# One transfer of indices issued ahead of three memsets on GpSimd, in an eight-core gated cross-attention block

## The chip, the cores and the metric

The kernel runs on the 8 NeuronCores of one Trainium2 chip. Each core takes 2 of the 16 batches and all of the weights; nothing is exchanged between cores. Each core has five engines with an instruction stream of their own: TensorE (PE, its weight loads apart as PEld), VectorE (DVE), ScalarE (ACT), GpSimd (POOL) and SyncE (SP). Transfers are issued by SP, ACT and POOL and run on the core's 16 DMA engines. The metric is the device time of the slowest core in microseconds.

## The reference, cut to what matters

```python
x = x + tanh(g_xattn[0]) * L0_xattn(layernorm(x), ctx, mask, mask, Wq, bq, Wk, bk, Wv, bv)   # 16 heads of 8
x = x + tanh(g_ffn[0])   * L0_ffn(layernorm(x), w_r, b_r, w1, b1, w2, b2)                    # top-64-of-128 routed gelu MLP
x = x + tanh(g_xattn[1]) * L1_xattn(layernorm(x), ctx, ctx, gamma)                           # 8 heads of 16
x = x + tanh(g_ffn[1])   * L1_ffn(layernorm(x), lut, gate_idx, up_idx, down_idx)             # silu MLP

# L1_ffn: every weight is an index into a table of 16 values
gate, up = x @ lut[gate_idx].T, x @ lut[up_idx].T          # 688 x 256 indices each
return (silu(gate) * up) @ lut[down_idx].T                 # 256 x 688 indices
```

Here x is 16 x 128 x 256 in float32, and the layer norm runs over the last axis.

## The kernel before, in words

Each engine's work is a list of steps in `ORDER`, one list per engine, written out by hand; an engine runs its list from left to right, and semaphores alone tie the lists together. A step is written `name.batch.number` (or `name.chunk.number`).

The weights of the last MLP don't exist in memory: they are looked up on the chip. The indices come in nine chunks (`idx.0.0` to `idx.8.0`, L989), each 128 partitions by up to 2048 numbers in bf16, into a ring of three buffers. Per chunk four masks are made (`mask.c.k`: three by VectorE at L411, one by ScalarE at L415), and TensorE multiplies each mask by a small table (`lut.c.k`) into one PSUM bank; ScalarE copies the result into the weights (`place`). The table is made by VectorE in the step `table.0.0` (L861 to L879). Chunks 0 and 1 are consumed inside layer 0's attention.

The start of a core goes like this. SP issues the transfers of the masks' rows, the context, x, the tables, layer 1's first keys, and then the large weights of the first MLP (L443); ACT issues `first`, the projections' weights and the identity (L684). GpSimd clears three small buffers (`clear`, L998 to L1000), then the 128 x 2048 tile of the values V (`zeros.0.1`, L1008), then the placement tile place0 in two halves (`blank.0.0`, L1023 and L1024), and issues chunks 0, 1 and 2 of the indices. ScalarE waits for the blanks and for `first`, and copies the identity into place0 (`spread`, L698), then spreads the mask row (L689). TensorE projects the context into keys (which VectorE takes in `ktake`, L825) and into values. VectorE computes the layer norm of x: statistics (L797 to L801), a power on GpSimd (L996), and the scaling (L814). TensorE then projects the queries and, with matmuls against place0 (`selk0`, `selq0`), selects the heads' rows into strips. From there VectorE builds the table, makes the first mask `mask.0.0`, and reduces the first maxima (`max0`, L887). The order of VectorE there is:

```python
... scale.1.0 table.0.0 mask.0.0 max0.0.0 max0.0.1 shift0.0.0 qrest.1.0 ...
```

TensorE's order at that place is `max0.0.0`, then `selk0.1.1`, `max0.0.1`, and then `lut.0.0`, which reads the first mask. All of TensorE's matmuls are issued by one helper at L453.

The steps that the change touches issue or clear these:

```python
def load_indices(c):
    pool.dma_start(idx16[:, c % INDEX_RING, ...], a["indices"][:, ...]).then_inc(indices_loaded[c], 16)
# zeros.0.1: nc.gpsimd.memset(V[0][...], 0.0)          blank.0.0: two memsets of place0, 128 x 1024 each
```

Of the kernel before, what the change touches and what calls it, by code (L numbers as in the profile page):

```python
# [118 lines left out]
def program(engine):  # L119

    for step in ORDER[engine].split():
# [44 lines left out]
        place.6.0 mask.8.3 place.7.0 place.8.0 tanh.0.0 tanh.0.1 tanh.0.2 tanh.0.3 tanh.0.4 takex3.1.0 tanh.0.5 tanh.1.0 tanh.1.1 tanh.1.2 tanh.1.3  # L166
        tanh.1.4 tanh.1.5""",
    "pool": """
        clear.0.0 zeros.0.1 blank.0.0 idx.0.0 idx.1.0 idx.2.0 krest.0.0 pow.0.0 relus.0.0 ones.0.0 pow.1.0 krest.1.0 zeros.0.0 blank.1.0 idx.3.0
        idx.4.0 pow.0.1 zeros.0.2 bias.0.0 idx.5.0 pow.1.1 bias.1.0 pow.0.2 pow.1.2 idx.6.0 idx.7.0 idx.8.0 pow.0.3 pow.1.3""",  # L170
    "sp": """
        negs.0.0 mrow2.0.0 ctx.0.0 x.0.0 tables.0.0 k1.0.0 shifted.0.0 w1.0.0 w2.0.0 later.0.0 v1.0.0 k1.1.0""",
# [965 lines left out]
```

## Time and profile before

| | |
|---|---|
| time of the kernel, median of 2 runs | 131.8 us (131.53 to 132.07) |
| the profiled execution's own time | 131.23 us |
| span of its slowest core (core 1) | 129.1 us; the eight cores 127.0 to 129.1 |
| busy share on core 1 | PE 92%, PEld 62%, DVE 73%, ACT 60%, POOL 17% |
| the chain that ended last, by engine | PE 67%, DMA 9%, DVE 9%, issue 6%, ACT 4%, POOL 3% |
| its largest DMA part | idx<-in_indices, 9% |
| moved by DMA | 9.56 MB; POOL's queue (q0) 4.26 MB, SP's (q1) 4.82, ACT's (q10) 0.27 |

The span runs from the first to the last instruction of a core; the device time is some 2 us longer. The shares of busy time are means over the span. The chain of waits is followed back from the last instruction, at each step to what released it; a transfer in it counts from its issue to its landing. In the rows below, a value in square brackets is the time that an engine stood idle just before an instruction, and what ended it. DMA queues are named by numbers: q0 is GpSimd's, q1 SP's, q10 ACT's.

### The profile page before, as it was taken

Reading aid. Unit: us, or ns where it says so; the run is one execution under the profiler, and the core shown is the slowest. Engines: PE = TensorE matmul, PEld = TensorE weight load, DVE = VectorE, ACT = ScalarE, POOL = GpSimd, SP = SyncE. Lnnn points to the kernel's source line nnn. Section 1 sums busy time; section 2 is a strip of 40 time slices with the busy share of each in tenths; the row PEclk is TensorE's granted clock in tenths of the full one; section 3 lists DMA queues with packets and bytes.
Section 4 is the critical chain, followed back from the end, with each engine's and each line's share of the span. In section 5 each row is a group of like instructions: output and inputs, shape, how many; then the busy total and the mean of one; then the engine's idle time right before and its main releaser. Section 6 shows DMA issues by size and latency. Waiting matters only on the chain.

```text
span 129.1 us, 3522 instructions; the slowest of 8 cores (127.0 to 129.1 us)
## 1 busy us (share of the span) xinstructions
PE 119.1 (92%) x1370; PEld 80.0 (62%) x1370; DVE 94.0 (73%) x204; ACT 77.5 (60%) x143; POOL 22.5 (17%) x47
## 2 busy tenths in 40 slices
PE   6969959998999999999999999999999978999991
PEld 4459628445546455568699775665565424899970
DVE  2377589779898899589695299959995794385621
ACT  4438872583697657856973616669399687524210
POOL 8968000100001003044144001100100200010000
PEclk9999975699999999999999999999999999999999
DMA  3999999996006300003400000530540610000011
GB/s 88 219 224 203 196 204 208 338 275 147 8 0 105 62 0 5 0 5 31 80 5 0 0 0 0 94 76 5 74 89 5 105 22 0 5 0 3 0 41 41
DMA packets 4519, 9.56 MB, mean 74 GB/s; under 512 B 660, under 2 KB 2454, under 8 KB 4504
## 3 DMA queue, kind: packets, MB, share of 16 engines
q0 software_dynamic: 1296, 4.26, 20.6%
q1 hardware_dynamic: 3064, 4.82, 12.5%
q10 hardware_dynamic: 144, 0.27, 0.9%
q8 instruction: 11, 0.18, 0.6%
q14 instruction: 4, 0.03, 0.1%
HBM read 13.34 MB, written 0.26 MB: 105 GB/s over the span
## 4 chain that ended last, share of the span: by engine, by line
PE 67%; DMA 9%; DVE 9%; issue 6%; ACT 4%; POOL 3%; ACTq 0%; DVEq 0%; POOLq 0%
PE psum L453 49%; PE od L453 17%; DMA idx<-in_indices 9%; DVE mx L887 3%; POOL V L1008 1%; ACT masks L415 1%; DVE masks L411 1%; ACT L773 1%; ACT P L755 1%; DVE x L960 1%; POOL place L1023 1%; POOL place L1024 1%; DVE xn L814 1%; DVE mxw L904 1%; DVE stat L797 1%
## 5 line engine op out<-in xcount | busy, mean ns | idle before, releaser
L887 DVE TENSOR_REDUCE mx<-psum 128x4 f32<-128x1024 f32 x24 | 28.8, 1221 | 6.6 <-PE psum L453 6.6
L755 ACT ACTIVATE P<-psum 128x1024 f32<-128x1024 f32 x24 | 23.6, 1023 | 11.8 <-PE psum L453 11.4
L453 PE MATMUL psum<-masks,table 128*32 128x512 bf16 (+2 forms) x432 | 25.3, 369 | 3.1 <-DVE masks L411 1.6
L415 ACT ACTIVATE masks<-idx,relu_bias 128x2048 bf16<-128x2048 bf16 (+2 forms) x9 | 16.5, 1835 | 5.1 <-PE psum L453 5.1
L411 DVE TENSOR_SCALAR masks<-idx,tables 128x2048 bf16<-128x2048 bf16 (+2 forms) x27 | 17.9, 696 | 1.5 <-DMA idx<-in_indices 1.5
L453 PEld LDWEIGHTS psum<-masks,table 128*32 128x32 bf16 x432 | 10.6, 97 | 12.7 <-issue 5.9
L989 POOL DMA_DIRECT2D idx<-in_indices x9 | 5.3, 587 | 43.0 <-ACT masks L415 32.7
L453 PE MATMUL od<-P,V 128*32 128x256 f32 x192 | 12.8, 384 | 0.0
L453 PE MATMUL od<-P,ones 128*32 128x256 f32 x192 | 12.6, 380 | 0.0
L453 PE MATMUL psum<-KT,QT 26*128 26x256 f32 (+1 forms) x96 | 11.2, 332 | 0.7 <-ACT P L755 0.2
L996 POOL TENSOR_TENSOR rstd<-rstd,mhalf 128x1 f32<-128x1 f32 x8 | 4.9, 614 | 39.0 <-DVE rstd L801 39.0
L719 ACT CAST QT<-psum 128x256 fp32r<-128x256 f32 x16 | 5.8, 383 | 9.3 <-PE psum L453 9.2
L453 PEld LDWEIGHTS psum<-KT,QT 26*128 26x128 f32 (+1 forms) x96 | 7.4, 194 | 5.4 <-issue 4.7
L453 PE MATMUL psum<-QT,KT 28*128 28x256 f32 (+1 forms) x96 | 8.9, 324 | 0.0
L453 PEld LDWEIGHTS psum<-QT,KT 28*128 28x128 f32 (+1 forms) x96 | 5.9, 189 | 4.6 <-issue 3.3
L453 PE MATMUL psum<-w,h 128*128 128x256 f32 x32 | 8.2, 388 | 0.2 <-ACT h L773 0.2
L453 PEld LDWEIGHTS od<-P,ones 128*32 128x32 f32 x192 | 5.9, 110 | 4.0
L453 PE MATMUL psum<-xT,w 128*128 128x128 f32 x64 | 7.9, 276 | 0.0
L453 PEld LDWEIGHTS psum<-xT,w 128*128 128x128 f32 x64 | 7.6, 192 | 0.4 <-issue 0.3
L453 PEld LDWEIGHTS od<-P,V 128*32 128x32 f32 x192 | 5.2, 109 | 3.7 <-issue 0.2
L773 ACT ACTIVATE h<-psum,later 128x128 f32<-128x128 f32 x16 | 4.9, 373 | 3.5 <-PE psum L453 3.5
L912 DVE RECIPROCAL recip<-od 128x256 f32<-128x256 f32 x4 | 7.0, 1751 | 0.0
(137 smaller groups left out, 197.1 us busy)
## 6 DMA issues: line engine op xcount, KB each, us to landing
idx<-in_indices POOLq DMA_DIRECT2D x6, 512.0 KB, 7.7
w<-in_L_ffn_w SPq DMA_DIRECT2D x2, 1024.0 KB, 17.3
k_raw<-in_k SPq DMA_DIRECT2D x2, 512.0 KB, 11.5
idx<-in_indices POOLq DMA_DIRECT2D x2, 352.0 KB, 11.3
V<-in_v SPq DMA_DIRECT2D x1, 512.0 KB, 16.9
idx<-in_indices POOLq DMA_DIRECT2D x1, 384.0 KB, 4.7
later<-in_later SPq DMA_DIRECT2D x1, 325.0 KB, 22.6
first<-in_first ACTq DMA_DIRECT2D x1, 261.0 KB, 3.0
```

The source lines that it names most:

```text
L411: engine.tensor_scalar(to, source, entry[:, k:k + 1], None, ALU.is_equal).then_inc(index_masks_ready["dve"], 1)
L415: engine.activation(to, source, ACT.Relu, bias=relu_bias[:, j:j + 1], scale=(-1.0, 1.0)[j]).then_inc(index_masks_ready["act"], 1)
L453: return nc.tensor.matmul(o, l, r, start=start, stop=stop, skip_group_check=True)
L719: nc.scalar.copy(QT[i][:, b, k, :], bank(f"turn{i}", b, k)[:, 0:T]).then_inc(shift_in_place[i][b], 1)
L755: nc.scalar.activation(P[:, slot:slot + PAIR, :, :].rearrange("p u s t -> p u (s t)"), score_banks(name, b, k), ACT.Exp, scale=L.scale).th ...
L773: nc.scalar.activation(h[:, b, k, :], bank("up0", b, k)[:, 128 * f:128 * f + 128], ACT.Gelu_apprx_tanh, bias=b1[:, k:k + 1]).then_inc(gelu ...
L797: nc.vector.bn_stats(stat[:, i, b, :], x[:, b, :]).then_inc(norm_steps[i][b], 1)
L814: nc.vector.tensor_scalar(xn[k][:, b, :], x[:, b, :], *two).then_inc(norm_steps[k][b], 2)
L887: nc.vector.tensor_reduce(mx[i][:, b, :, PAIR * k:PAIR * k + PAIR].rearrange("p s u -> p u s"), score_banks(name, b, k).rearrange("p u (s ...
L912: nc.vector.reciprocal(recip[:, b, :], od[:, T:2 * T]).then_inc(s, 1)
L989: pool.dma_start(idx16[:, c % INDEX_RING, 0:IDX0[c + 1] - IDX0[c]], a["indices"][:, IDX0[c]:IDX0[c + 1]]).then_inc(indices_loaded[c], 16)
L996: nc.gpsimd.tensor_tensor(rstd[:, k, b:b + 1], rstd[:, k, b:b + 1], mhalf[:, :], ALU.pow).then_inc(norm_steps[k][b], 1)
```

## The change

In GpSimd's list the step `idx.0.0`, the issue of the first chunk, moves ahead of the clearing of the values' tile and of the two placement blanks. No other list and no code changes.

```diff
     "pool": """
-        clear.0.0 zeros.0.1 blank.0.0 idx.0.0 idx.1.0 idx.2.0 krest.0.0 pow.0.0 relus.0.0 ones.0.0 pow.1.0 krest.1.0 zeros.0.0 blank.1.0 idx.3.0
+        clear.0.0 idx.0.0 zeros.0.1 blank.0.0 idx.1.0 idx.2.0 krest.0.0 pow.0.0 relus.0.0 ones.0.0 pow.1.0 krest.1.0 zeros.0.0 blank.1.0 idx.3.0
         idx.4.0 pow.0.1 zeros.0.2 bias.0.0 idx.5.0 pow.1.1 bias.1.0 pow.0.2 pow.1.2 idx.6.0 idx.7.0 idx.8.0 pow.0.3 pow.1.3""",
```

On GpSimd at the program's start, the instructions stand as follows, with - for before and + for now (V is the values' tile, place the placement tile, shifted and mhalf two small constants):

```order
@@ -8,8 +8,9 @@
 L999 MEMSET shifted 128x16
 L1000 MEMSET mhalf 128x1
+L989 DMA idx<-in_indices 128x2048
 L1008 MEMSET V 128x2048
 L1023 MEMSET place 128x1024
 L1024 MEMSET place 128x1024
-L989 DMA idx<-in_indices 128x2048 x2
+L989 DMA idx<-in_indices 128x2048
 L989 DMA idx<-in_indices 128x1408
 L1042 ISA
```

One of the two full chunks moved up past three memsets; the other and the shorter third chunk stay where they were.

On SP at the program's start, the queue whose transfers run beside it, the instructions are these, before and now (mrow is the mask's row, k_raw layer 1's first keys, w the first MLP's weights):

```order
L443 DMA negs<-in_negs 2x130
L443 DMA mrow<-in_mrow 2x512
L443 DMA ctx<-in_ctx 128x2x256
L443 DMA xin<-in_x 128x2x256
L443 DMA tables<-in_tables 128x40
L443 DMA k_raw<-in_k 128x1024
L440 DMA shifted<-in_tables 96x4 [waits shifts_cleared]
```

Nothing moved on SP; the chunk of indices is now issued while SP stands at the first of these rows, and was issued after the last of them.

## Rows read from the trace of the kernel before

**Rows 1.** The cores: span, and mean granted clock of TensorE.
```profile
core 1: 129.1 us, clock 0.974
...
core 3: 127.2 us, clock 1.000
core 4: 127.2 us, clock 0.997
...
core 7: 127.9 us, clock 1.000
```

**Rows 2.** The chain of waits, core 1: start us, us, what.
```profile
4.47 12.04 DMA idx<-in_indices
```

**Rows 3.** VectorE in order of time, core 1: start us, us, instruction.
```profile
6.81 0.42 DVE L797 BATCH_NORM_STATS2 stat<-xin 128x6 f32<-128x256 f32 x1
...
14.55 0.56 DVE L879 TENSOR_TENSOR table<-tables,pieces 128x384 bf16<-128x384 f32 x1
16.61 0.75 DVE L411 TENSOR_SCALAR masks<-idx,tables 128x2048 bf16<-128x2048 bf16 x1 [1.50 <-DMA idx<-in_indices]
```

**Rows 4.** VectorE in order of time, core 3.
```profile
7.62 0.42 DVE L797 BATCH_NORM_STATS2 stat<-xin 128x6 f32<-128x256 f32 x1
...
15.84 0.75 DVE L411 TENSOR_SCALAR masks<-idx,tables 128x2048 bf16<-128x2048 bf16 x1
```

**Rows 5.** VectorE in order of time, core 4.
```profile
7.79 0.43 DVE L797 BATCH_NORM_STATS2 stat<-xin 128x6 f32<-128x256 f32 x1
```

**Rows 6.** x: SP's timeline on core 3, then issues (us to landing), cores 3, 4.
```profile
1.92 0.47 SPq L443 DMA_DIRECT2D xin<-in_x  x1
...
xin<-in_x SPq DMA_DIRECT2D x1, 256.0 KB, 5.0
...
xin<-in_x SPq DMA_DIRECT2D x1, 256.0 KB, 5.9
```

**Rows 7.** Queues' packets, MB, share; core 1, us 4:16, 8:9, 17:18, 60:61.
```profile
DMA packets 1251, 2.51 MB, mean 209 GB/s; under 512 B 396, under 2 KB 726, under 8 KB 1251
...
q0 software_dynamic: 5, 0.02, 10.1%
...
q0 software_dynamic: 33, 0.14, 78.8%
q1 hardware_dynamic: 35, 0.04, 13.9%
...
q0 software_dynamic: 22, 0.06, 83.7%
```

**Rows 8.** GpSimd in order of time, core 1.
```profile
0.94 1.79 POOL L1008 MEMSET V<- 128x2048 f32 x1
...
4.47 1.76 POOL L989 DMA_DIRECT2D idx<-in_indices  x3
...
58.85 0.62 POOL L989 DMA_DIRECT2D idx<-in_indices  x1
```

**Rows 9.** ScalarE in order of time, core 1.
```profile
4.61 1.09 ACT L698 CAST place<-first 128x128 fp32r<-128x128 f32 x5 [1.99 <-POOL place L1024]
```

**Rows 10.** Core 1 by stretches: busy us (count) of five engines, PEclk, DMA share, GB/s.
```profile
18.00:20.00 2.00, 2.00 (x15) 0.76 (x8) 1.93 (x5) 0.58 (x1) 0.00 (x0) 0.50 1.09 198
```

**Rows 11.** TensorE in order of time: core 3, then two rows of core 1.
```profile
10.36 0.67 PE L453 MATMUL psum<-xn,first 128*128 128x256 f32 x2
...
13.17 0.36 PE L453 MATMUL psum<-qh,place 128*128 128x256 f32 x1
...
14.08 0.28 PE L453 MATMUL psum<-ql,place 128*128 128x256 f32 x1
...
14.90 0.50 PE L453 MATMUL psum<-KT,QT 26*128 26x256 f32 x4
...
20.77 0.56 PE L453 MATMUL psum<-qh,place 128*128 128x256 f32 x1
...
22.41 0.41 PE L453 MATMUL psum<-ql,place 128*128 128x256 f32 x1
```

## The prediction, made before the changed kernel ran

> **What bounds the kernel now.** I read the spans of the eight cores first, then the chain of waits of the slowest one, then its VectorE rows beside those of an undisturbed core, and last the DMA queues. The time is that of the slowest core: core 1 with 129.1 us and a mean granted clock of 0.974, against 127.2 us on cores 3 and 4 at 1.000 and 0.997 [rows 1]. On core 1 the chain of the first 17 us is GpSimd's clearing, and then one transfer: chunk 0 of the indices, issued at 4.47 us and 12.04 us under way [rows 2]. VectorE builds the table up to 14.55 + 0.56 = 15.11 us and then stands 1.50 us for that chunk, so its first mask starts at 16.61 [rows 3]. In VectorE's order all maxima of layer 0 stand behind this mask, and TensorE's next work is the lookup that reads it.
>
> On core 3 the picture is different: the first mask starts at 15.84 us, and no wait is named at it [rows 4]. There the indices are just in time, and the row that sets the mask is the first batch-norm statistic at 7.62 us: from it to the mask is 15.84 - 7.62 = 8.22 us of VectorE's own chain. Core 4's statistic is at 7.79 [rows 5]. So the wait for chunk 0 is what core 1 loses, but it isn't a wait of every core, and **what stands just behind it is the arrival of x**: SP issues it at 1.92 us, and it lands at 1.92 + 5.0 = 6.9 on core 3 and 1.92 + 5.9 = 7.8 on core 4 [rows 6].
>
> The wait on core 1 costs a second time. TensorE had nothing to do while the mask was late, and after that its granted clock stands at 0.50, the 1.2 GHz level [rows 10]. Core 1's mask is 16.61 - 15.84 = 0.77 us behind core 3's, but its end is 1.9 us behind; so about 1.1 us is an estimate of what the slow stretch costs.
>
> **The change, part by part.** (a) GpSimd issues chunk 0 at about 0.95 us, where the clearing of V starts now, instead of 4.47 [rows 8]: 3.5 us earlier. One issue takes 1.76 / 3 = 0.59 us of GpSimd [rows 8]. (b) The clearing of V and the two blanks move back by this 0.59 us; chunks 1 and 2 are issued when they are now, since the sum of the work ahead of them is the same. (c) ScalarE's five copies into the blanks wait for GpSimd [rows 9], so they end at 4.61 + 1.09 + 0.59 = 6.3 us instead of 5.7. Behind them ScalarE spreads the mask row, which VectorE's key copy reads; the first statistic stands behind that copy. I cost (c) at nothing in the sum, because the cover is x (below), which comes later still; without x's delay the price is between nothing and the whole 0.59 us.
>
> (d) The transfer itself. By its tile it is 128 rows of 4 KB, 0.524 MB, and it now runs beside the weights, the context and x, beside which nothing of GpSimd's queue ran before. How fast: between 4 and 16 us the engines move 209 GB/s on the mean [rows 7], so it is 2.5 us of all 16 engines. Who pays: from 17 to 18 us GpSimd's queue sends 33 packets and SP's queue 35, but 0.14 against 0.04 MB [rows 7]. The queues take turns by the packet, and a packet of indices is four times as long as one of context or x. So when chunk 0 is in the engines' queues before x is through, nearly all of it goes ahead of x's last packet, and x lands **up to 2.5 us later**. The lower bound is nothing, if the first packets come after x's last.
>
> When do they come? Issued at 4.47 us, the queue's first five packets stand in the window from 8 to 9 us, 3.5 to 4.5 us later, with busy engines; issued at 58.85 us, with idle engines, they stand in the window from 60 to 61, about 1.2 us later [rows 7, 8]. From 0.95 us this gives a first packet between 2.1 and 5.4 us. The engines are idle at 0.95 and busy from about 2 us; I take the middle, 3 to 4 us. x's 256 rows of 1 KB stand behind 256 of the context in SP's queue, so anything under some 5 us still holds back x by nearly the whole 2.5 us. The Trainium skill ("DMA: Bandwidth & Descriptors", Latency and other measured facts) gives about 1 us to the first byte on this path; the row at 58.85 us agrees, the row at 4.47 us doesn't. By it the packets would be there at 2 us in every case and the second rival would fall away; by the rows it keeps its chance.
>
> (e) The sum by core. Core 3: x lands at 6.9 + 2.5 = 9.4, statistic at about 9.5 instead of 7.62, +1.9; the mask follows 8.22 us later, at 17.7. Chunk 0 has long landed. 127.2 + 1.9 = 129.1 us. Core 4: 7.8 + 2.5 = 10.3, statistic 10.4 instead of 7.79, +2.6: 129.8 us. Core 1: its statistic at 6.81 moves by the 2.5 us at most, the table's end from 15.11 to 17.6 and the mask with it, 1.0 later than 16.61; but TensorE's lookup waits at this place no longer for indices, and the slow stretch of 1.1 us goes: 129.0 us. The slowest core of the eight is then some 129.8 us, +0.7 on 129.1. TensorE waits for the same loads, now longer and ahead of its first dense stage; I add 0.9 us for one core out of eight with a slow stretch, an estimate somewhat under core 1's 1.1 of today [rows 1, 10]. Together +1.6 us. The profiled execution took 131.23 us with its span of 129.1, so 132.8; the median of the two runs is 131.8, 0.57 above the profiled one, and half of that gives **133.1 us**. What was a wait for indices on a few cores becomes a wait for x on all of them.
>
> **Rivals.** *First: chunk 0 delays x, and the clock falls in the select stage too* (slower by over 2%). VectorE's first maximum needs the strips that TensorE selects from x. On core 3 this stage runs at the full clock: eight of its matmuls start from 13.17 to 14.08 us, 0.13 us apart. Eight of the same shape on core 1 at the 1.2 GHz level start from 20.77 to 22.41, 0.23 apart [rows 11]. From the projection at 10.36 us to 14.1 the dense stage is 3.7 us long on core 3, and at the low level it would be 0.23 / 0.13 = 1.8 times that, +3.0. The scores are ready at 14.90 + 0.50 = 15.4 [rows 11], and VectorE is free for them at 15.84 + 0.75 = 16.6 [rows 4]: 1.2 us of slack. So a core that is at the low level for the whole stage adds 1.8 to the sum of (e): on core 4 131.6 us, +2.5, which is 133.7 by the profiled run and 134.3 by the median, and 135 with some more lost on TensorE ahead of the stage. It decides at about 1.2 us of lost time in the stage, from where the slack is gone. For it: TensorE has to wait some 2 us longer for x just ahead of this stage. Against it: the rows of before show a fall only after the wait at 16 us. Chance 0.17.
>
> *Second: the loads are through before the packets come.* Then x stays where it is, the masks of all cores follow their tables, core 1 loses wait and slow stretch, and the slowest core is core 7 with 127.9 us [rows 1]: -1.2, 130.0 to 130.6 us. The Trainium skill says this in its rules ("DMA: Bandwidth & Descriptors", Rules for kernel authors): issue a transfer early, compute, and wait for it late, since the fixed cost is then hidden. The trace shows the late wait on core 1, not yet an early issue. For it: the 3.5 to 4.5 us to the first packet beside busy engines. Against it: idle engines at 0.95 us. Chance 0.19. It can't well be faster by 2%: that would need 126.5 us, under the best core of cores 3 and 4.
>
> *Third: the loads barely notice and (c) shows.* Then x loses little (the packets come at the end of x), and the end moves by up to 0.59 us of (c) on 127.9 us: 128.5, -0.6, 130.6 to 131.2 us. I count it with the second.
>
> **Numbers.** Main case 0.64: 131.8 to 134.3, from the sum by the profiled run without a slow stretch to one that uses up the slack; likeliest 133.1. First rival 0.17, 133.7 to 135.2. Second and third 0.19, 130.0 to 131.2. The range from 130.6 to 135.0 leaves out half of the fastest cases and the top of the first rival, together under 2 in 10. 2% is about what a measurement of this kernel can tell from no change: under 129.2 is faster, over 134.4 slower. Faster 0.04 (the tail of the second rival), slower 0.19 (most of the first rival and the top of the main case), within 0.77.
>
> **What would show it.** Chunk 0 under way from about 1 us and landed by 7 to 9 us; the row of x's issue with 6.5 to 7.5 us to landing instead of 4.7 to 5.9; the first statistic at 9 to 10.5 us on every core; no idle time before the first mask named for the indices; the mask at 17 to 18.5 us. The select stage's matmuls 0.13 us apart if the first rival is wrong, 0.23 apart if it is right. I am wrong in the main step if x still lands near 6.6 to 7.8 us: then the queue's first packets will stand past 5 us and the slowest core will be near 128 us. I am wrong on the chain if x lands late and the masks don't.

## The result, and the profile after

| | before | changed |
|---|---|---|
| median time | 131.63 us (10 runs, 130.06 to 132.23) | 137.56 us (11 runs, 135.66 to 139.53) |
| ratio, 95% interval | | 1.0441 [1.0378, 1.0504]: slower |
| profiled execution | 131.23 us, slowest span 129.1 | 137.16 us, slowest span 135.0 |

The time lies above the forecast's range (130.6 to 135.0). Ratios and intervals, here and below, leave out executions in which the four cores of one die stand over 1% behind those of the other at a lower clock, or which took over 1.5% more than the fastest of their kernel; medians and ranges are over all. The cores of the changed kernel, span and mean granted clock; cores 5 and 7 ran at the full clock throughout and are as slow as the rest to within 1.6 us:

```profile
core 5: 133.6 us, clock 1.000
core 6: 135.0 us, clock 0.962
core 7: 133.4 us, clock 1.000
```

The chain of waits of the slowest core, core 6, over its first 32 us (start us, us, what). Where core 1 had the indices here [rows 2], there is now a transfer of 1 KB, the shifts that the table is built from:

```profile
5.04 14.87 DMA shifted<-in_tables
22.10 0.75 DVE masks L411
```

VectorE in order of time on core 6 (start us, us, instruction, and in brackets the idle time before it and what ended it):

```profile
7.37 0.48 DVE L825 SCALAR_TENSOR_TENSOR kf<-psum,first,mrow 128x256 f32<-128x256 f32 x1 [1.30 <-ACT mrow L689]
11.31 0.43 DVE L797 BATCH_NORM_STATS2 stat<-xin 128x6 f32<-128x256 f32 x1 [3.45 <-DMA xin<-in_x]
...
20.01 0.17 DVE L861 COPY coef<-tables 128x4 f32<-128x4 f32 x1 [2.87 <-DMA shifted<-in_tables]
...
22.10 0.75 DVE L411 TENSOR_SCALAR masks<-idx,tables 128x2048 bf16<-128x2048 bf16 x1
```

Against [rows 3 to 5] the mask has lost its wait for the indices, and ahead of it stand two others: 3.45 us for x, and then 2.87 us for the shifts. The eight masks start at 20.97 to 22.58 us; on cores 1, 3 and 4 they stood at 16.61, 15.84 and 15.84. Core 5, which never lost the clock, shows that the delay isn't the clock's. There the long wait is for the context, which landed 9.3 us after its issue: VectorE stands 6.05 us for the projection of it, then only 0.18 for x, and 0.37 for the shifts.

```profile
12.11 0.48 DVE L825 SCALAR_TENSOR_TENSOR kf<-psum,first,mrow 128x256 f32<-128x256 f32 x1 [6.05 <-PE psum L453]
12.78 0.43 DVE L797 BATCH_NORM_STATS2 stat<-xin 128x6 f32<-128x256 f32 x1 [0.18 <-DMA xin<-in_x]
...
22.20 0.75 DVE L411 TENSOR_SCALAR masks<-idx,tables 128x2048 bf16<-128x2048 bf16 x1
```

The transfers issued on core 6 (KB each, us from issue to landing). x, at 5.0 and 5.9 before [rows 6], takes 9.4; the shifts, of which the second took 5.5 to 6.0 on the eight cores before, take 12.7 and 14.9:

```profile
first<-in_first ACTq DMA_DIRECT2D x1, 261.0 KB, 3.1
...
xin<-in_x SPq DMA_DIRECT2D x1, 256.0 KB, 9.4
...
shifted<-in_tables SPq DMA_DIRECT2D x1, 1.5 KB, 12.7
shifted<-in_tables SPq DMA_DIRECT2D x1, 1.0 KB, 14.9
```

Who holds the engines is in the queues of core 0 from 4 to 8 us (packets, MB, share of 16 engines; q0 is GpSimd's, q1 SP's):

```profile
DMA packets 185, 0.46 MB, mean 115 GB/s; under 512 B 10, under 2 KB 93, under 8 KB 185
...
q0 software_dynamic: 94, 0.38, 88.1%
q1 hardware_dynamic: 91, 0.09, 9.2%
```

One packet of GpSimd's takes 0.881 x 16 x 4 / 94 = 0.60 us of an engine here (0.48 to 0.60 on the eight cores, the earliest being the slowest), and the engines together move 115 GB/s, not 209 [rows 7].

The even count of 94 against 91 is core 0's; the others run from 89 against 37 (core 3) to 110 against 208 (core 1). In the kernel before, from 11 to 15 us, where both queues have rows of 4 KB to move, the counts are within 4% of each other on every core. First core 1 of that kernel, then core 6 of the changed one from 5 to 7 us, while x is still under way:

```profile
q0 software_dynamic: 104, 0.39, 64.8%
q1 hardware_dynamic: 103, 0.42, 32.3%
```
```profile
q0 software_dynamic: 55, 0.23, 83.5%
q1 hardware_dynamic: 17, 0.02, 3.0%
```

In those two microseconds the eight cores together send 442 packets of GpSimd's and 187 of SP's. So SP's small rows got less than every second turn while the chunk was starting; why stays open.

A likely reason for the price is on the page, in megabytes that are the same before and after the change: the DMA moves 9.56 MB, and the HBM is read for 13.34.

```profile
DMA packets 4519, 9.56 MB, mean 71 GB/s; under 512 B 660, under 2 KB 2454, under 8 KB 4504
...
q0 software_dynamic: 1296, 4.26, 20.5%
...
HBM read 13.34 MB, written 0.26 MB: 101 GB/s over the span
```

The indices are int32 in memory and bf16 in their buffer; the transfer casts them, so each 4 KB written is 8 KB read. The records count what is written. Chunk 0 is 0.524 MB of records and 1.05 MB of reads.

### The profile page after: what moved, and what is told of

The parts are those of the page before. It is cut to its first block, busy times and chain, and to the rows that moved or that the text cites. A ratio compares the mean times of both kernels' runs of the same rounds, so it can differ in the third digit from the quotient of the medians.

```text
span 135.0 us, 3522 instructions; the slowest of 8 cores (132.4 to 135.0 us)
## 1 busy us (share of the span) xinstructions
PE 123.5 (91%) x1370; PEld 83.0 (61%) x1370; DVE 94.6 (70%) x204; ACT 77.6 (57%) x143; POOL 22.7 (17%) x47
## 2 busy tenths in 40 slices
DMA packets 4519, 9.56 MB, mean 71 GB/s; under 512 B 660, under 2 KB 2454, under 8 KB 4504
## 3 DMA queue, kind: packets, MB, share of 16 engines
HBM read 13.34 MB, written 0.26 MB: 101 GB/s over the span
## 4 chain that ended last, share of the span: by engine, by line
PE 62%; DVE 12%; DMA 11%; issue 6%; ACT 3%; SPq 3%; POOL 0%; DVEq 0%; ACTq 0%
PE psum L453 45%; PE od L453 16%; DMA shifted<-in_tables 11%; DVE mx L887 5%; SPq L443 2%; ACT masks L415 1%; SPq L440 1%; DVE masks L411 1%; ACT L773 1%; ACT P L755 1%; DVE x L960 1%; DVE xn L814 1%; DVE mxw L904 1%; DVE stat L797 1%; DVE mxw L902 1%
## 5 line engine op out<-in xcount | busy, mean ns | idle before, releaser
L755 ACT ACTIVATE P<-psum 128x1024 f32<-128x1024 f32 x24 | 23.6, 1022 | 12.2 <-PE psum L453 11.8
L453 PEld LDWEIGHTS psum<-masks,table 128*32 128x32 bf16 x432 | 10.8, 98 | 12.8 <-issue 4.4
L453 PE MATMUL od<-P,ones 128*32 128x256 f32 x192 | 12.6, 380 | 0.0
```

The source lines that it names most:

```text
L453: return nc.tensor.matmul(o, l, r, start=start, stop=stop, skip_group_check=True)
L755: nc.scalar.activation(P[:, slot:slot + PAIR, :, :].rearrange("p u s t -> p u (s t)"), score_banks(name, b, k), ACT.Exp, scale=L.scale).th ...
```

## The experiments

**Theory:** chunk 0, dear because it reads double, goes ahead of most of SP's small early loads (the expectations say: takes turns with them); x (on some cores the context) and the shifts come late, and the mask with them. **Rival A:** GpSimd's delay of the clearing and of the blanks. **Rival B:** the granted clock. Further rivals stand at their runs. Each ratio is to the kernel before, run beside it on the same chip. "x" is the median over the eight cores of the time from x's issue to landing: 5.1 us before, 9.35 in the changed kernel.

### What costs: the transfer and its cast, not the issue

An added copy of chunk 0, early, in the kernel before:

```diff
-        clear.0.0 zeros.0.1 blank.0.0 idx.0.0 ...
+        clear.0.0 early.0.0 zeros.0.1 blank.0.0 idx.0.0 ...
+                elif name == "early":
+                    pool.dma_start(masks[:, 3, :], a["indices"][:, 0:2048]).then_inc(early_loaded, 16)
```

(The first mask of that buffer waits for `early_loaded`.) 

> The kernel before, its order untouched, with one added transfer: GpSimd, where the changed kernel issues chunk 0, loads the same chunk (the same 2048 columns, int32 cast to bf16) into a mask buffer that is not yet in use; chunk 0 itself still follows where it was. Theory (turns, priced by the bytes read: 1.05 MB at 209 GB/s, 5 us): x lands 4 to 5 us later than before, as in the changed kernel, the shifts too, and the time is 137 us or more (1.04 or more), although chunk 0 is not issued early. Rival C (what costs is something that chunk 0's own early landing does, not its transfer): 131.6 to 132.5 us. Rival A (the 0.59 us of the issue on GpSimd) can't be told from the theory here and has a kernel of its own later.

Measured: 138.82 us, 1.0677 [1.0605, 1.0748]. x 9.35, the changed kernel's own figure, and masks from 21.72 to 23.52 us, though chunk 0 itself was issued behind the blanks as before. The loss is above the change's 4.4%: the copy is a transfer more. Rival C falls. The same with half the bytes read and as many written:

```diff
-                    pool.dma_start(masks[:, 3, :], a["indices"][:, 0:2048])...
+                    pool.dma_start(masks[:, 3, :].bitcast(I32), a["indices"][:, 0:1024])...
```

> As the run with the early copy, but the added transfer loads 1024 of the columns as int32, without a cast: the bytes written (0.524 MB, 4 KB a row) and the number of packets are the same, the bytes read are half. Theory with the cast as the mis-sized term: the added transfer takes the engines 2.5 us instead of 5, so x lands about 2.3 us later than in the kernel before instead of 4.6, and the time lies about half way, 133.5 to 135 us. Rival D (bytes written or packets are what counts, the cast costs nothing): the same landing of x and the same time as with the cast copy, 137 us or more.

Measured: 133.0 us, 1.0196 [1.0141, 1.0252]; x 7.6. The queues of core 0 from 4 to 8 us in this run:

```profile
q0 software_dynamic: 134, 0.49, 62.2%
q1 hardware_dynamic: 261, 0.28, 21.4%
```

0.622 x 16 x 4 / 134 = 0.30 us a packet of 4 KB, half of the 0.60 with the cast; on the eight cores it is 0.26 to 0.33, against 0.46 to 0.60 in the run with the cast copy. x loses 2.5 us against 4.25, and the time follows. Rival D falls: the price is a term that the forecast had wrong, and 2.5 us is what it would have been without a cast.

Half the change itself:

```diff
-        clear.0.0 zeros.0.1 blank.0.0 idx.0.0 idx.1.0 ...
+        clear.0.0 half.0.0 zeros.0.1 blank.0.0 half.0.1 idx.1.0 ...
+                elif name == "half":
+                    pool.dma_start(idx16[:, 0, 1024 * k:1024 * (k + 1)], a["indices"][:, 1024 * k:1024 * (k + 1)])...
```

> Half the change: chunk 0 in two transfers of 1024 columns, the first where the changed kernel issues the chunk, the second where the kernel before does. GpSimd's delay (one issue ahead of the values' tile) is that of the changed kernel in full; the early bytes are half (0.262 MB written, 0.524 MB read). Theory (turns, priced by the bytes read): x is delayed by half of the changed kernel's 4.3 us, about 2.2 us; time 133 to 135 us (1.012 to 1.027). A delay that goes with the act of issuing, whatever the size, gives the changed kernel's 137.5 us.

Measured: 133.2 us, 1.0175 [1.0128, 1.0222], inside what the theory expected; x 8.1, +3.0 where it expected 2.2. GpSimd's issue ahead of the clearing is paid in full here (V at 1.99 us, as in the changed kernel), so it isn't what costs 4.4%. A row of this half is read as 4 KB and written as 2, and takes 0.28 to 0.41 us of an engine from 4 to 8 us: near the uncast row that is read as 4 KB and written as 4. That fits a price by the bytes read; a cast that by itself doubles the price of what is written would give the same, and no run separates the two. x's issue on core 4 in the three runs (cast copy, plain copy, half), after 5.9 before [rows 6]:

```profile
xin<-in_x SPq DMA_DIRECT2D x1, 256.0 KB, 9.1
```
```profile
xin<-in_x SPq DMA_DIRECT2D x1, 256.0 KB, 7.6
```
```profile
xin<-in_x SPq DMA_DIRECT2D x1, 256.0 KB, 8.1
```

### GpSimd's delay alone

```diff
-        clear.0.0 zeros.0.1 blank.0.0 idx.0.0 ...
+        clear.0.0 delay.0.0 zeros.0.1 blank.0.0 idx.0.0 ...
+                elif name == "delay":
+                    nc.gpsimd.memset(unused[:, :], 0.0)
```

> The kernel before, all transfers where they were, with a memset of an unused tile (128 x 680 fp32, about 0.6 us) on GpSimd in the place where the changed kernel issues chunk 0. It delays the values' tile, the blanks, ScalarE's copies behind them and the issue of chunks 0 to 2 alike. Rival A (this delay is what costs): 137 us, 1.04. Theory (turns): x and the shifts land where they did before, chunk 0 lands 0.6 us later, which the cores that wait for it pay: 131.0 to 132.0 us, 1.000 to 1.008.

Measured: 132.43 us, 1.0103 [1.0035, 1.0171]: 0.4 us more than the theory expected and far from rival A's 137. x and the shifts land as before on seven cores (5.1 to 5.9 and 5.3 to 6.3 us); core 7 has 6.2 and 9.5, for which no run gives a cause. On core 4 VectorE's row of the mask shows the part that a late chunk 0 has in it, where the kernel before has its mask at 15.84 and no wait:

```profile
16.18 0.75 DVE L412 TENSOR_SCALAR masks<-idx,tables 128x2048 bf16<-128x2048 bf16 x1 [0.60 <-DMA idx<-in_indices]
```

Rival A falls as the main cause. The delay here is 0.60 us; the changed kernel's is 1.05 (below). The run with half the chunk has those 1.05 us in full and loses 1.75% with the half transfer included.

### A later issue

```diff
-        clear.0.0 zeros.0.1 blank.0.0 idx.0.0 ...
+        clear.0.0 zeros.0.1 idx.0.0 blank.0.0 ...
```

> The kernel before with chunk 0 issued by GpSimd between the clearing of the values' tile and the blanks: some 1.8 us earlier than in the kernel before and 1.7 us later than in the changed one. The blanks and ScalarE's copies behind them come 0.59 us later, as in the changed kernel; the values' tile does not. Theory (turns with a chunk that reads double): chunk 0's packets begin between the two kernels', so ctx is through on every core, x is caught on some of them (landing 6 to 9 us after its issue) and the shifts are late on most; the slowest core decides, time 133 to 136 us (1.015 to 1.04). Rival A (GpSimd's delay of the blanks and of the copies behind them): the same cost as in the changed kernel, 137 us or more.

Measured: 1.0395 [1.0323, 1.0468]; three executions at 135.85 to 137.49 us. A fourth, the profiled one, took 613 us, with six of its cores at some 610 us, and isn't in the ratio. The ratio is at the upper end of the theory's band and a hair under rival A's figure: alone it tells little between them, but it shows that an issue 1.8 us ahead of the old place already costs nearly the whole loss. The two cores of the profiled execution that ran their usual time have the shifts 12.6 and 14.6 us after their issue, and VectorE waits 2.69 and 2.56 us for them, as the theory has it; x is late on one of the two (8.3 us).

### Which of the late transfers

The changed kernel with the shifts moved on SP's queue:

```diff
-        ... ctx.0.0 x.0.0 tables.0.0 k1.0.0 shifted.0.0 w1.0.0 ...
+        ... ctx.0.0 x.0.0 shifted.0.0 tables.0.0 k1.0.0 w1.0.0 ...
```

> The changed kernel, with one thing more: on SP's queue the shifts' transfer stands right behind x, ahead of the tables and of the masks' 512 KB (k_raw). Theory (turns between two queues): chunk 0 and SP's early loads take turns packet by packet, so x still lands near 10 to 11 us on the slow core, but the shifts no longer wait their turn behind k_raw and against chunks 1 and 2: they land near 12 us instead of 14.9, the first index mask starts near 19.5 instead of 22.1, and the time falls by about 2.6 us, to some 135 us (1.025 of the kernel before). Rival A (GpSimd's 0.59 us delay of the values' tile and of the blanks is what costs): nothing of that is changed, so 137.5 us. Rival B (the granted clock is what costs): the clock of the select stage stays where it is and so does the time, 137.5 us.

Measured: 136.58 us, 1.0516 [1.0426, 1.0606] in a set whose kernel before took 130.75. The median mask went where the theory put it, from 21.97 to 19.7 us, and four cores at the full clock end at 131.0 to 131.5 instead of 133.4 and 133.6. The slowest core hardly gained, and the ratio isn't below the changed kernel's 1.0441: by the time alone this mend gained nothing. The chain of core 7:

```profile
1.47 8.78 DMA ctx<-in_ctx
```

There chunk 0 had caught even the context, which stands ahead of x; its mask is at 22.64. So this run missed its time by 1.6 us (by the ratio, 1.025 was expected), on a transfer that the theory had not priced: the context landed after 7.5 us or more on four of the changed kernel's cores as well.

The changed kernel with chunks 1 and 2 issued later:

```diff
-        clear.0.0 idx.0.0 zeros.0.1 blank.0.0 idx.1.0 idx.2.0 krest.0.0 ... krest.1.0 zeros.0.0 blank.1.0 idx.3.0
+        clear.0.0 idx.0.0 zeros.0.1 blank.0.0 krest.0.0 ... krest.1.0 zeros.0.0 idx.1.0 idx.2.0 blank.1.0 idx.3.0
```

> The changed kernel, with chunks 1 and 2 issued by GpSimd behind its later constants instead of right behind the blanks; chunk 0 stays first. Theory (turns): x has only chunk 0 against it and lands where it did in the changed kernel (9 to 11.3 us), the shifts have no chunk 1 and 2 against them and land near 12 us instead of 14.9, the first mask starts near 20 us, the time falls by about 2 us to some 135.5 us, unless chunk 1 now comes late for its own masks. Rivals A (GpSimd's delay of 0.59 us) and B (the granted clock alone): 137.5 us, as the delay is the same and the matmuls are the same.

Measured: 135.85 us, 1.0425 [1.0374, 1.0476]; x 9.4, shifts 9.05 at the median instead of 14.85, masks 19.3 to 22.2. The shifts and the masks moved as the theory said. The ratio is the changed kernel's within the intervals, which is what rivals A and B forecast: this run's time doesn't speak against them. Rival A falls by the runs above, rival B by cores 5 and 7 of the changed kernel. Both mends together (the same two edits):

> The changed kernel with both mends at once: the shifts right behind x on SP's queue, and chunks 1 and 2 behind GpSimd's later constants. Chunk 0 stays first. It asks how much of the loss is left to x and ctx alone, with the shifts out of chunk 0's way. Theory (turns; on the slowest core chunk 0 catches ctx and x, which no order behind them can help): x lands 9 to 13 us after its issue as before the mends, the shifts just behind it, and the time stays at 135 to 136 us, as with the later chunks late alone. Rival F (the shifts' lateness was the whole of it, and the two single mends each left half of that): 132 to 133 us.

Measured: 135.15 us, 1.0314 [1.0265, 1.0363], as the theory said; rival F falls. x is still at 9.95, and VectorE on core 1 shows that it is x that is left:

```profile
11.89 0.43 DVE L797 BATCH_NORM_STATS2 stat<-xin 128x6 f32<-128x256 f32 x1 [4.04 <-DMA xin<-in_x]
...
20.13 0.75 DVE L411 TENSOR_SCALAR masks<-idx,tables 128x2048 bf16<-128x2048 bf16 x1
```

From statistic to mask are 20.13 - 11.89 = 8.24 us, the 8.22 that the forecast read from core 3 [rows 4]. So with the shifts out of the way 3.1% of the 4.4% are left, which are x's and the context's. That the shifts carry the other 1.3 points rests on this run, whose interval lies below the changed kernel's; neither mend alone lowered the ratio.

### The wait for the indices by another way

The kernel before, with SP held back until chunk 0 is there:

```diff
-        ... ctx.0.0 x.0.0 tables.0.0 k1.0.0 shifted.0.0 w1.0.0 ...
+        ... ctx.0.0 x.0.0 tables.0.0 shifted.0.0 hold.0.0 k1.0.0 w1.0.0 ...
+                if name == "hold":
+                    sp.wait_ge(indices_loaded[0], 16)
+                    continue
```

> A try at what the change was after, by the other end: GpSimd's order as in the kernel before; SP issues the shifts right behind the tables and then waits until chunk 0 has landed before it issues k_raw and the weights. Theory (turns): with no bulk transfer of SP's against it, chunk 0 has the 16 engines to itself from about 7 us, its 1.05 MB read take 5 us and it lands near 10 to 12 us after the span's start instead of 13 to 16, while x and the shifts stay where they were. The first mask no longer waits for it on any core (15.7 to 16 us on all); the weights come 4 to 5 us later and are needed only later. Cores at the full clock 127.2 us, the slowest no more than 128: time 129.5 to 130.5 us, 0.985 to 0.995 of the kernel before. Rival E (the held transfers, k_raw above all, become the new wait): 132 us or more.

Measured: 130.94 us, 0.9965 [0.9930, 0.9999]. It is the lowest ratio here, but a gain of 0.35% that is barely clear of none, and less than expected. The mechanism is there: on core 1 chunk 0 takes 7.7 us from its issue instead of 12.04 [rows 2], and no wait stands at the mask [rows 3]; nor does one on the other seven cores.

```profile
16.03 0.75 DVE L411 TENSOR_SCALAR masks<-idx,tables 128x2048 bf16<-128x2048 bf16 x1
```

It also shows the chunk with almost nothing beside it, the queues of core 0 from 6 to 10 us:

```profile
q0 software_dynamic: 138, 0.53, 97.4%
q1 hardware_dynamic: 15, 0.00, 0.2%
```

0.974 x 4 x 128 / 138 = 3.6 us of all engines for the chunk's 128 rows, and not 2.5. It also hints at how little the change could have won: with the wait for the indices gone and x not later, the kernel gains 0.35%. What the held weights cost in it isn't measured.

Control, the new order without the hold:

> Control for the kernel with the hold: SP's new order alone (the shifts right behind the tables, k_raw behind them), no hold, GpSimd as in the kernel before. Theory: in the kernel before the shifts land before they are needed, so their place buys nothing, chunk 0 still shares the engines with k_raw and the weights and is waited for on some cores: 131.0 to 131.8 us, the time of the kernel before within 0.3%. If it is as fast as with the hold (0.9965), it was the order and not the hold that gained.

Measured: 132.93 us, 1.011 [1.0052, 1.0167]: over what was expected. Chunk 0 landed 11.8 to 12.5 us after its issue (10.5 to 12.3 before), and seven of eight cores now wait for it at the mask (three before). So the gain is the hold's and not the order's; why the order alone slows chunk 0 stays open.

The hold with chunk 0 earlier (`zeros.0.1 idx.0.0 blank.0.0`):

> The same hold of SP's bulk transfers, and chunk 0 issued between the values' tile and the blanks (1.8 us earlier). Theory (turns): the shifts stand right behind the tables and nothing of SP's bulk is against them, so only x can be caught by chunk 0, on some cores by 1 to 3 us; chunk 0 itself is early enough in both, so the earlier issue buys nothing and costs what x loses: 131 to 133 us, slower than with the hold alone. If the time is that of the hold alone or less, the early issue is harmless once SP's order is mended, and the theory has the wrong loser.

Measured: ratio 1.0009 [0.9941, 1.0078], but over all twelve executions 130.65 to 135.25 with a median of 133.8. The profiled one shows a core that was caught, core 0, x's row and its mask:

```profile
xin<-in_x SPq DMA_DIRECT2D x1, 256.0 KB, 9.6
```
```profile
21.03 0.75 DVE L411 TENSOR_SCALAR masks<-idx,tables 128x2048 bf16<-128x2048 bf16 x1
```

On the other seven x took 4.1 to 6.7. Which cores are late changes from one execution to the next, so the size stays unclear; no execution shows a gain over the hold alone (130.13 the fastest there).

## Why the forecast was wrong

**The chain (a, e): right up to x, wrong behind it.** Chunk 0 was issued from 1.31 us, beside SP's issues of the context and x, and landed 9.6 us later on core 0 and 9.4 on core 6, near 10.8 and not by 7 to 9; no core waits for it any more. The wait moved to x, or to the context in its place, on all cores. But the mask didn't follow the first statistic by the 8.22 us of (e): on core 6 it is 22.10 - 11.31 = 10.79, and the difference is the wait for the shifts.

**Turns by the packet (d): the direction right, the turns not shown.** The first packets came when the forecast took them: core 0 has three of GpSimd's from 2 to 4 us, under 3 us after the issue. That nearly all of the chunk goes ahead of x's end is borne out. Equal turns are what the kernel before shows from 11 to 15 us (104 to 103); the changed kernel from 5 to 7 us has 442 to 187. The Trainium skill ("DMA: Bandwidth & Descriptors", Queues, rings and completion order) says that an engine goes round the queues and changes only between packets; with a row of the records taken for a packet, the first pair of counts agrees and the second doesn't.

**The price of the transfer (d): wrong.** The step that failed is the 2.5 us of all 16 engines for the 0.524 MB. It divided written bytes by a mean rate in which SP's uncast loads have their part, and left out the cast. The chunk costs 3.6 us by itself and held x back by 4.25. The forecast's own rows had the better price: 33 packets of GpSimd's queue with 78.8% of 16 engines in one microsecond [rows 7] are 0.788 x 16 / 33 = 0.38 us a packet, and 128 of them on 16 engines 3.1 us. Put 4.25 for 2.5 into the sum and core 4 goes to 131.5, the whole to about 134.8: still inside the range. So the price alone doesn't explain the miss.

**The rest of SP's queue (d): missed.** This step failed too, and with it the time left the range. The sum asked only what happens to x, and put the other transfers at nothing without a reason. Behind x stand the tables, k_raw and the shifts, and against these it is not one chunk but three without a pause. The shifts came after up to 15.2 us and not 6, and the mask another 1.8 us later: from 20.2 at the median (with the two mends) to 22.0. The context, ahead of x, was caught on half of the cores. With 1.8 for the shifts and 1.4 for the 0.9 of the clock (below) the sum comes to about 137.1, an estimate from these rows; 137.56 was measured.

**GpSimd (b, c): mis-sized, and covered by x.** The clearing of V moved by 1.05 us, not 0.59; GpSimd's and ScalarE's rows on core 6:

```profile
1.31 0.69 POOL L989 DMA_DIRECT2D idx<-in_indices  x1 [0.31 <-issue]
1.99 1.82 POOL L1008 MEMSET V<- 128x2048 f32 x1
```
```profile
5.69 1.10 ACT L698 CAST place<-first 128x128 fp32r<-128x128 f32 x5 [3.06 <-POOL place L1024]
```

V stood at 0.94 [rows 8], the copies at 4.61 [rows 9]. The cover held: after the key copy at 7.37 core 6 still waited 3.45 us for x.

**The clock (first rival): seen, not the main cause.** Core 6 in stretches (busy us and count of five engines, granted clock, DMA share, GB/s):

```profile
14.00:16.00 2.00, 2.00 (x8) 1.72 (x8) 0.91 (x4) 1.16 (x7) 1.62 (x3) 0.50 1.05 173
...
24.00:30.00 6.00, 5.84 (x39) 3.92 (x41) 5.24 (x8) 2.62 (x4) 0.64 (x1) 0.50 0.66 216
```

The select stage did run at the 1.2 GHz level here, after TensorE had been 0.34 us busy in the two microseconds before. But the shifts came later still: the masks of cores 6 and 5 stand at 22.10 and 22.20, so this stretch cost core 6 nothing at the mask. Cores 5 and 7 are as late there at the full clock. What the clock cost the slowest core lies behind the mask, where core 6 has its second slow stretch, from 24 to 30 us, and core 5 the full clock; an estimate of it is the difference of the two spans: 135.0 - 133.6 = 1.4 us, where the sum had 0.9. So the whole: 133.6 - 127.4 = 6.2 on core 5, +1.4 for the clock of the slowest, -1.7 because core 1's own loss of before (129.1 - 127.4) is gone: 5.9, the difference of the two slowest spans.

**The second and third rivals: wrong.** No core's x came through untouched. The Trainium skill's advice to issue early and wait late ("DMA: Bandwidth & Descriptors", Rules for kernel authors) cost 4.4% here; the late wait was bought with engine time that other transfers needed more.

## What to carry to other kernels

Price a transfer by the share of engine time that its packets take in a row, not by its bytes: here a cast from a type twice as wide took about twice as long per byte written. Before moving a transfer ahead, list every transfer that is then in flight with it, the smallest too, with the moment it is needed; here the bulk transfer held 76 to 91% of the engines' time from 4 to 8 us, and SP's loads 4 to 20%. If one transfer is late, holding back bulk that nobody needs yet can end the wait for it; here that won 0.35%, barely clear of none, where the earlier issue lost 4.4%.

## What the runs showed of the hardware that was not expected

A transfer of GpSimd's that casts int32 to bf16 took 0.48 to 0.60 us of an engine for each 4 KB written beside SP's loads (4 to 8 us, the eight cores), against 0.26 to 0.33 without a cast. Over those loads of 1 KB rows GpSimd's queue got more than every second turn, 442 packets to 187 from 5 to 7 us. One issue of GpSimd's, put ahead of its memsets, moved these by 1.05 us. A 1 KB transfer issued near 5 us took up to 15.2 us to land behind 512 KB of its own queue and three chunks of another's. The transfer of `first` on ScalarE's queue, started in the same microseconds as chunk 0, landed after 3.1 us as before.
